# A two-tower attention pooling kernel: bias matmuls ahead of layer 2's crossed part, first masks made in SBUF, weight groups sent whole

## The chip, the core and the metric

The kernel runs on one core of a Trainium2 chip. The metric is device time in microseconds for one execution, the median of three runs. The core has five instruction streams: TensorE (PE in the profile; PEld is its weight load), VectorE (DVE), ScalarE (ACT), GpSimd (POOL) and SyncE (SP), which here only issues DMAs. An engine's stream runs in order; streams meet through semaphores, on which an instruction waits before it starts. A DMA is issued by the stream it stands in, and lands some microseconds later.

## The reference

For 2048 users, two sequences of 200 tokens of 16 numbers each go through the same attention; its pooled results and three embeddings go through a small network.

```
def din_attention(target, seq, length, p):
    t = jnp.broadcast_to(target[:, None, :], seq.shape)
    inp = jnp.concatenate([t, seq, t - seq, t * seq], axis=-1)
    h = dice(inp @ p['aW1'] + p['ab1'], p['aal1'])          # 64 -> 16
    h = dice(h @ p['aW2'] + p['ab2'], p['aal2'])            # 16 -> 8
    score = (h @ p['aW3'] + p['ab3'])[..., 0]
    mask = jnp.arange(L, dtype=jnp.int32)[None, :] < length[:, None]
    score = jnp.where(mask, score, 0.0)
    return jnp.einsum('bl,bld->bd', score, seq)

emb = jnp.concatenate([user_emb, pool1, target1_emb, pool2, target2_emb], axis=1)
return mlp(emb, p)                                          # 80 -> 32 -> 16 -> 1
```

`dice(x, a)` is `p*x + (1-p)*a*x` with `p = sigmoid(x)`. All is float32.

## The kernel before

The 4096 sequences are worked off in `NT` = 64 tiles of 64. A tile's tokens are `X` (819 KB, 128 partitions). Since the target is the same for a sequence's 200 tokens, the first layer's product with target, token, difference and product is folded into one weight matrix per user (`Wc`, made by POOL in `user_weights`) and one bias per user. The weights must stand in a block form `W`: SP spreads them, for a group of `TW` = 3 tiles at once, with 8 DMAs of 36 KB from `Wc` to `W` (`spread_weights`, four of them to a half). The biases go to DRAM once, as three bf16 parts, and come back for each group into `cb1` and `cb2` with 4 small DMAs (`load_biases`, two to a part). On TensorE a bias is added by a matmul of these rows with a constant, `hot`.

The masks (token index < length) are made by VectorE in `Mc`, stored to DRAM, and come back spread over eight partitions for two tiles at once (`load_masks`, `M2`). POOL multiplies the second layer's result by the mask (`Hm`, line 664).

The stages are pipelined in slots, one tile per slot. In slot s TensorE does, in this order: the crossed half of layer 2 of tile s-1 (line 743, into `x2`), layer 1 of tile s in a narrow first half (bias at 710, tokens at 717, into `x1`), the rest of layer 2 (755, 743, 764), the wide second half of layer 1 (727, 734), and the score of tile s-2 (773, 779). ScalarE activates each half of layer 1 (line 401; semaphore `silu1_done`) and layer 2 (line 411), VectorE gates layer 2 (line 578; `h2_done`) and pools the scores with the tokens (line 586; `ttr_done`, which also frees `X`'s buffer; there are `RX` = 6). Slots 0 to 2 stand in the code one by one, slots 3 to 62 are a loop of ten turns of six slots on TensorE, the rest again one by one. The other engines have no loop.

The waits for a slot's loads (`wait_for_loads`: tokens, and at every third tile weights and biases) stand one slot early, between the wide half and the score:

```
                layer1_wide(s, 1)
                if TW <= s + 1 < NT:
                    wait_for_loads(s + 1, turn)
            if s >= 2:
                ...
                score(t)
```

SP's order for slot s is a loop of its own: masks for two tiles at even s (waits for a score), tokens of tile s+3 (waits for `ttr_done`), at s = 3k the first half of the next group's weights (waits for `x2_done`) and its first two bias loads, at s = 3k+1 the second halves, then at most one late parameter load.

## Time and profile before

| | us |
|---|---|
| runs (three) | 404.42 median, 402.31 to 408.6 |
| profiled execution, its own time | 407.22 |
| its span, first to last instruction | 405.4 |
| TensorE busy (share of the span) | 330.1 (81%) |
| VectorE / ScalarE / GpSimd busy | 250.3 / 173.3 / 179.3 |
| granted TensorE clock, mean | 0.945 |

The span is what the trace covers. A busy TensorE is not TensorE at its peak, since the ends of matmuls are modelled. In the rows below a line number is that of the kernel before, `<-` names what an operation reads, and the brackets at a row's end say how long the engine was idle before it and what it is thought to have waited for.

### The profile page before, as it was taken

What the parts mean: (1) busy time and instruction counts of PE and PEld (TensorE: products, weight loads), DVE (VectorE), ACT (ScalarE), POOL (GpSimd) and SP (SyncE); (2) the same over time, 40 slices, a digit from 0 to 9 for tenths busy, and PEclk for the clock granted to TensorE, in tenths of its full rate; (3) what the DMA queues carried; (4) which work ended last, traced back from release to release, by engine and by line L of the source; (5) the groups of instructions that cost most, each with busy time, mean ns of one, the idle gap of its engine ahead of it and who ended that gap; (6) DMA issues with size and microseconds to landing.
All of it is one profiled execution on the core that took longest, in us unless ns stands there. A gap on an engine that the chain in (4) does not pass through costs nothing.

```text
span 405.4 us, 21261 instructions
## 1 busy us (share of the span) xinstructions
PE 330.1 (81%) x9058; PEld 213.8 (53%) x9058; DVE 250.3 (62%) x1250; ACT 173.3 (43%) x279; POOL 179.3 (44%) x205
## 2 busy tenths in 40 slices
PE   4671496789689799798799979979879979989964
PEld 3440254456366466465456645646556646656642
DVE  5861254467477567586657756737666757767762
ACT  1442053445355255455535535535435555555521
POOL 2606046255255545635655546535553562342420
PEclk9997589999899899999989999989999999999995
DMA  6539926747667767777857777766686786784000
GB/s 176 186 64 300 299 51 195 212 143 228 177 166 214 223 207 225 224 209 210 225 172 219 226 213 198 208 203 198 202 222 187 236 244 180 233 254 135 6 2 1
DMA packets 51409, 75.76 MB, mean 187 GB/s; under 512 B 36384, under 2 KB 38832, under 8 KB 51376
## 3 DMA queue, kind: packets, MB, share of 16 engines
q1 hardware_dynamic: 50512, 74.92, 63.7%
q10 hardware_dynamic: 864, 0.47, 0.6%
q8 instruction: 13, 0.21, 0.2%
q14 instruction: 20, 0.16, 0.1%
HBM read 67.12 MB, written 2.24 MB: 171 GB/s over the span
## 4 chain that ended last, share of the span: by engine, by line
PE 43%; SPq 21%; DMA 15%; DVE 9%; issue 8%; POOL 2%; ACT 0%; ACTq 0%; DVEq 0%; POOLq 0%
SPq L266 13%; PE x L743 8%; PE sc L779 8%; DMA cb<-bias_parts 7%; PE x L717 7%; DMA W<-Wc 6%; DVE junk L586 6%; PE x L764 5%; PE x L734 4%; PE sc L773 4%; SPq L256 3%; SPq L250 2%; POOL Hm L664 2%; PE x L710 2%; PE x L727 2%
## 5 line engine op out<-in xcount | busy, mean ns | idle before, releaser
L664 POOL TENSOR_TENSOR Hm<-H,M 128x800 f32<-128x800 f32 x64 | 110.2, 1722 | 195.0 <-issue 89.0
L586 DVE CUSTOM_DVE_ANT_0 junk<-sc,X 128x200 f32<-128x200 f32 x512 | 151.6, 362 | 61.2 <-PE sc L779 61.2
L401 ACT ACTIVATE G<-x 128x800 f32<-128x800 f32 x128 | 107.3, 838 | 169.4 <-PE x L717 163.1
L578 DVE SCALAR_TENSOR_TENSOR H<-x,ratio,G 128x400 f32<-128x400 f32 x128 | 75.2, 629 | 79.8 <-ACT G L411 79.8
L743 PE MATMUL x<-X,W 64*32 64x200 f32 x2048 | 82.7, 358 | 9.8 <-issue 6.3
L743 PEld LDWEIGHTS x<-X,W 64*32 64x32 f32 x2048 | 46.0, 143 | 54.7 <-issue 51.4
L411 ACT ACTIVATE G<-x 128x400 f32<-128x400 f32 x128 | 57.5, 501 | 34.3 <-PE x L764 34.3
L717 PE MATMUL x<-X,W 64*32 64x200 f32 x2048 | 66.3, 354 | 1.2 <-issue 1.2
L764 PE MATMUL x<-G,BD 64*32 64x400 f32 x1024 | 63.9, 503 | 1.7 <-issue 1.7
L779 PE MATMUL sc<-Hm,W3s 32*64 32x400 f32 x1024 | 57.7, 515 | 0.0
L773 PE MATMUL sc<-M,b3s 32*64 32x400 bf16 x512 | 24.3, 355 | 40.8 <-DMA cb<-bias_parts 14.3
L734 PE MATMUL x<-X,W 64*64 64x200 f32 x1024 | 54.9, 332 | 0.0
L717 PEld LDWEIGHTS x<-X,W 64*32 64x32 f32 x2048 | 50.9, 140 | 4.5 <-issue 1.5
L734 PEld LDWEIGHTS x<-X,W 64*64 64x64 f32 x1024 | 45.7, 193 | 0.3
L586 DVE DVE_READ_ACCUMULATOR2_ANT pooled<- 128x1 f32 x512 | 42.6, 83 | 0.0
L773 PEld LDWEIGHTS sc<-M,b3s 32*64 32x64 bf16 x512 | 8.5, 101 | 56.7 <-issue 55.4
L627 POOL TENSOR_TENSOR Wt<-tT,Dall 128x192 f32<-128x192 f32 x64 | 33.8, 528 | 5.7 <-DVE BDc L509 5.7
L631 POOL TENSOR_TENSOR Wc<-Wt,Dall 128x192 f32<-128x192 f32 x64 | 33.5, 524 | 5.0
L755 PE MATMUL x<-hot,cb 64*32 64x400 bf16 x512 | 29.8, 341 | 3.7 <-issue 3.5
L727 PEld LDWEIGHTS x<-hot,cb 64*64 64x64 bf16 x256 | 7.3, 103 | 43.5 <-issue 40.5
L710 PE MATMUL x<-hot,cb 64*32 64x400 bf16 x512 | 27.0, 353 | 2.3 <-DMA cb<-C3a 2.1
L764 PEld LDWEIGHTS x<-G,BD 64*32 64x32 f32 x1024 | 26.7, 109 | 2.9 <-issue 2.4
(97 smaller groups left out, 139.1 us busy)
## 6 DMA issues: line engine op xcount, KB each, us to landing
X<-in_tokens_t SPq DMA_DIRECT2D x64, 800.0 KB, 5.7
M<-mask_rows SPq DMA_DIRECT2D x32, 400.0 KB, 4.5
W<-Wc SPq DMA_DIRECT2D x160, 36.0 KB
mask_rows<-Mc SPq DMA_DIRECT2D x2, 700.0 KB
cb<-bias_parts SPq DMA_DIRECT2D x42, 4.5 KB
cb<-bias_parts SPq DMA_DIRECT2D x40, 9.0 KB
bias_parts<-C3a SPq DMA_DIRECT2D x2, 192.0 KB, 3.1
big<-in_cbig ACTq DMA_DIRECT2D x1, 333.5 KB, 4.0
```

Source lines behind the costliest of these rows:

```text
L266: sp.dma_start(W[16 * g:16 * g + 16, k, 0:ts, :, g % 4].rearrange("p t m n -> p (t m) n"), Wc[16 * g:16 * g + 16, group % RS, 0:ts].rearra ...
L401: nc.scalar.activation(G1[:, s % 2, a].rearrange("p (n m) -> p n m", n=2), x1[:, :, 0:W2C], ACT.Silu).then_inc(silu1_done, 1)
L411: nc.scalar.activation(G2[:, t % 2, b * W2C:b * W2C + W2C], x2[:, b, 0:W2C], ACT.Silu).then_inc(silu2_done, 1)
L578: nc.vector.scalar_tensor_tensor(out=H2[:, t % 2, half], in0=x2[:, b, 0:W2C], scalar=ratio[:, A_2:A_2 + 1], in1=G2[:, t % 2, half], op0=AL ...
L586: last = nc.vector.tensor_tensor_reduce(out=junk[:, u], in0=sc[:, 2 * c + a, b * L:b * L + L], in1=X[:, t % RX, u * L:u * L + L], scale=1. ...
L664: nc.gpsimd.tensor_tensor(Hm[:, t % 2], H2[:, t % 2], M2[:, t // TM % RM, t % TM], ALU.mult).then_inc(hm_done, 1)
L717: last = mm(x1[at:at + 32, r, c * L:c * L + L], weights(t, r, u, m, m + 1), X[64 * r:64 * r + 64, t % RX, u * L:u * L + L], start=False, s ...
L734: last = mm(x1[64 * b:64 * b + 64, r, c * L:c * L + L], weights(t, r, u, 0, 2), X[64 * r:64 * r + 64, t % RX, u * L:u * L + L], start=Fals ...
L743: last = mm(x2[32 * q:32 * q + 32, b, r * L:r * L + L], weights(t, r, u, 2, 3), X[64 * r:64 * r + 64, t % RX, u * L:u * L + L], skip_group ...
L764: last = mm(x2[32 * q:32 * q + 32, b, 0:W2C].rearrange("p (r l) -> p r l", r=2), BD2[64 * b:64 * b + 64, :], G1[64 * b:64 * b + 64, t % 2, ...
L773: mm(sc[64 * r:64 * r + 64, q, 0:W2C].rearrange("p (b l) -> p b l", b=2), b3s[32 * q:32 * q + 32, :], M2[32 * q:32 * q + 32, t // TM % RM, ...
L779: last = mm(sc[64 * r:64 * r + 64, q, 0:W2C].rearrange("p (b l) -> p b l", b=2), W3s[32 * q:32 * q + 32, :], Hm[32 * q:32 * q + 32, t % 2, ...
```

## The change

It changes the order on TensorE and SP and how the first four masks come about.

- **Weight groups whole.** At s = 3k SP issues both halves of the next group's weights and all four bias loads; at s = 3k+1 nothing of a group.
- **Bias matmuls first.** Layer 1's narrow half is cut in two. Its bias matmuls (`layer1_bias`) now begin the slot, ahead of layer 2's crossed part; they wait for the activation that empties `x1` and, at every third tile, for the biases.
- **Waits for loads at layer 1.** The waits for tokens and weights stand ahead of the narrow half's token matmuls of the same slot, no longer ahead of the score before.
- **First masks in SBUF.** The first `M_DIRECT` = 4 tiles' masks are written by VectorE straight into `M2`. For that their lengths are loaded once more (`lens8`), spread over the partitions by two TensorE matmuls, and picked out by VectorE. The store of all masks to DRAM is one pair of DMAs, issued after VectorE has finished its second slot, and the first load of masks is that of tiles 4 and 5.
- **Small ones.** Tokens of tile 3 are loaded earlier, those of 4 and 5 ahead of the mask store; ScalarE issues the load of `big` ahead of that of `k8`; the split of layer 2's biases into three parts takes four VectorE steps, not eight.

```diff
+M_DIRECT = 2 * TM
             sp.wait_ge(bias2_stored, 16)
             load_biases(0, 1)
+            load_x(3)
+            for half in range(2):
+                spread_weights(1, half)
+            for part in range(2):
+                load_biases(1, part)
+            for t in range(4, RX):
+                load_x(t)
             sp.wait_ge(mask_ready, 1)
             for c in range(2):
-                sp.dma_start(mask_dram[c].rearrange("n t m -> t n m")[0:8],
-                             Mc[c:16:2].rearrange("p a g b m -> p (a g) (b m)")).then_inc(mask_stored, 16)
-            spread_weights(1, 0)
-            sp.wait_ge(mask_stored, 32)
-            for group in range(2):
-                load_masks(group)
-            for t in range(3, 5):
-                load_x(t)
-            spread_weights(1, 1)
-            for part in range(2):
-                load_biases(1, part)
-            for c in range(2):
-                sp.dma_start(mask_dram[c].rearrange("n t m -> t n m")[8:],
-                             Mc[16 + c:P:2].rearrange("p a g b m -> p (a g) (b m)")).then_inc(mask_stored, 16)
+                sp.dma_start(mask_dram[c].rearrange("n t m -> t n m"),
+                             Mc[c:P:2].rearrange("p a g b m -> p (a g) (b m)")).then_inc(mask_stored, 16)
...
-                    if s + TM == 8:
-                        sp.wait_ge(mask_stored, 64)
+                    if s + TM == M_DIRECT:
+                        sp.wait_ge(mask_stored, 32)
                     load_masks(s // TM + 1)
...
-                group, half = s // TW + 1, s % TW
-                if 2 <= group and group * TW < NT and half < 2:
-                    if half == 0:
-                        sp.wait_ge(x2_done, s)
-                    spread_weights(group, half)
-                    load_biases(group, half)
+                group = s // TW + 1
+                if s % TW == 0 and 2 <= group and group * TW < NT:
+                    sp.wait_ge(x2_done, s)
+                    for half in range(2):
+                        spread_weights(group, half)
+                    for half in range(2):
+                        load_biases(group, half)
...
+            act.dma_start(big[:], cbig).then_inc(big_in, 16)
             act.dma_start(k8[:],
                           params[0:8, K_W8:K_W8 + 3].unsqueeze(0).to_broadcast([16, 8, 3])).then_inc(k8_in, 16)
-            act.dma_start(big[:], cbig).then_inc(big_in, 16)
...
+            def first_mask(t):
+                for b in range(2):
+                    for r in range(2):
+                        last = nc.vector.tensor_scalar(
+                            M2[:, t // TM, t % TM, (2 * b + r) * L:(2 * b + r) * L + L], iota[:],
+                            lens_at[:, b, t, r:r + 1], None, ALU.is_lt)
+                last.then_inc(first_masks, 1)
...
-            masks(1, 4).then_inc(mask_ready, 1)
+            for t in range(2):
+                first_mask(t)
...
+            for t in range(2, M_DIRECT):
+                first_mask(t)
+            masks(1, 2)
...
+                if s == 1:
+                    masks(2, 3)
+                if s == 2:
+                    masks(3, 4).then_inc(mask_ready, 1)
...
-                pool.wait_ge(m_in[t // TM % RM], 16 * (t // TM // RM + 1))
+                if t < M_DIRECT:
+                    pool.wait_ge(first_masks, t + 1)
+                else:
+                    pool.wait_ge(m_in[t // TM % RM], 16 * loads_of_masks(t // TM))
...
             def slot(s, turn=None):
+                if s < NT:
+                    evacuated = count(2 * s, turn, 12)
+                    loads(s, turn)
+                    first_wait(turn)
+                    wait_for_biases(s, turn)
+                    if s == 0:
+                        pe.wait_ge(lens_taken, 2)
+                    else:
+                        pe.wait_ge(silu1_done, evacuated)
+                    layer1_bias(s, 0)
                 if 1 <= s <= NT:
...
                     layer2_crossed(t)
                 if s < NT:
-                    evacuated = count(2 * s, turn, 12)
                     first_wait(turn)
-                    if s < TW:
-                        wait_for_loads(s)
-                        pe.wait_ge(first_w, s + 1)
-                    if s >= 1:
-                        pe.wait_ge(silu1_done, evacuated)
+                    wait_for_tokens(s, turn)
                     layer1_narrow(s, 0)
...
                     layer1_wide(s, 1)
-                    if TW <= s + 1 < NT:
-                        wait_for_loads(s + 1, turn)
```

On TensorE, in the loop, from the wide half of a slot whose successor begins a group, to that successor's narrow half; `cb_in`, `w_in` and `x_in` are the loads of biases, weights and tokens, `hot_in` a wait long satisfied. Before:

```order
L734 MATMUL x<-X,W 64x200 x8
L773 MATMUL sc<-M,b3s 64x400 [waits cb_in0,ttr_done,w_in0,hm_done,x_in0,hot_in]
L773 MATMUL sc<-M,b3s 64x400 x7
L779 MATMUL sc<-Hm,W3s 64x400 x8
L833 ISA
L743 MATMUL x<-X,W 32x200 [waits h2_done,hot_in]
L743 MATMUL x<-X,W 32x200 x7
L710 MATMUL x<-hot,cb 32x400 [waits silu1_done,hot_in]
L710 MATMUL x<-hot,cb 32x400 x7
L717 MATMUL x<-X,W 32x200 x16
```

And the same place now:

```order
L779 MATMUL x<-X,W 64x200 x8
L818 MATMUL sc<-M,b3s 64x400 [waits hm_done,ttr_done]
L818 MATMUL sc<-M,b3s 64x400 x7
L824 MATMUL sc<-Hm,W3s 64x400 x8
L878 ISA
L753 MATMUL x<-hot,cb 32x400 [waits silu1_done,cb_in0,hot_in]
L753 MATMUL x<-hot,cb 32x400 x7
L788 MATMUL x<-X,W 32x200 [waits h2_done,hot_in]
L788 MATMUL x<-X,W 32x200 x7
L762 MATMUL x<-X,W 32x200 [waits w_in0,x_in0,hot_in]
L762 MATMUL x<-X,W 32x200 x15
```

The score lost the three waits for loads; the bias matmuls, with the wait for biases, moved ahead of the crossed ones, and the waits for weights and tokens stand behind both.

On SP, from slot 3k (here k = 3, ahead of which the mask load is due) to the tokens after it; `x2_done` comes from TensorE's layer 2, `ttr_done` from VectorE's pooling, `sc_done` from the score. Before:

```order
L250 DMA X<-in_tokens_t 128x1600 [waits ttr_done] x2
L266 DMA W<-Wc 16x9x64 [waits wc_ready,x2_done]
L266 DMA W<-Wc 16x9x64 x3
L256 DMA cb<-bias_parts 6x1x768 x2
L272 DMA M<-mask_rows 128x1x1600 [waits sc_done]
L250 DMA X<-in_tokens_t 128x1600 [waits ttr_done]
L266 DMA W<-Wc 16x9x64 [waits wc_ready]
L266 DMA W<-Wc 16x9x64 x3
L259 DMA cb<-bias_parts 6x384 x2
```

And now:

```order
L263 DMA X<-in_tokens_t 128x1600 [waits ttr_done] x2
L279 DMA W<-Wc 16x9x64 [waits wc_ready,x2_done]
L279 DMA W<-Wc 16x9x64 x3
L279 DMA W<-Wc 16x9x64 [waits wc_ready]
L279 DMA W<-Wc 16x9x64 x3
L269 DMA cb<-bias_parts 6x1x768 x2
L272 DMA cb<-bias_parts 6x384 x2
L285 DMA M<-mask_rows 128x1x1600 [waits sc_done]
L263 DMA X<-in_tokens_t 128x1600 [waits ttr_done]
```

The second half of the weights and the last two bias loads moved ahead of the mask load and of the token load, whose waits now come behind the whole group.

At the start, SP goes from the second layer's first biases to slot 3 as follows. Now:

```order
L272 DMA cb<-bias_parts 6x384 [waits bias2_stored]
L263 DMA X<-in_tokens_t 128x1600
L279 DMA W<-Wc 16x9x64 [waits wc_ready]
L269 DMA cb<-bias_parts 6x1x768 x2
L263 DMA X<-in_tokens_t 128x1600 x2
L352 DMA mask_rows<-Mc 64x8x800 [waits mask_ready]
L285 DMA M<-mask_rows 128x1x1600 [waits mask_stored]
L279 DMA W<-Wc 16x9x64 [waits wc_ready,x2_done]
```

(rows that only repeat are left out). Before, the first store of masks stood ahead of all weights of group 1; now the only one stands behind them and ahead of the weights of group 2.

## Rows read from the trace of the kernel before

**Rows 1.** Timeline, the score's first matmuls: start, us, engine, line, operation, idle before.

```profile
40.90 0.56 PE L773 MATMUL sc<-M,b3s 32*64 32x400 bf16 x8 [8.83 <-DMA W<-Wc]
...
86.99 0.38 PE L773 MATMUL sc<-M,b3s 32*64 32x400 bf16 x8
...
138.15 0.38 PE L773 MATMUL sc<-M,b3s 32*64 32x400 bf16 x8 [2.93 <-POOL Hm L664]
...
186.01 0.38 PE L773 MATMUL sc<-M,b3s 32*64 32x400 bf16 x8 [1.07 <-DMA cb<-bias_parts]
190.60 0.38 PE L773 MATMUL sc<-M,b3s 32*64 32x400 bf16 x8
195.29 0.38 PE L773 MATMUL sc<-M,b3s 32*64 32x400 bf16 x8
203.07 0.38 PE L773 MATMUL sc<-M,b3s 32*64 32x400 bf16 x8 [3.03 <-POOL Hm L664]
...
378.10 0.38 PE L773 MATMUL sc<-M,b3s 32*64 32x400 bf16 x8
```

**Rows 2.** Timeline of SP's queue, 190 to 200 us: one group's loads.

```profile
190.03 2.52 SPq L266 DMA_DIRECT2D W<-Wc  x4
192.60 1.32 SPq L256 DMA_DIRECT2D cb<-bias_parts  x2
...
195.02 0.59 SPq L250 DMA_DIRECT2D X<-in_tokens_t  x1
195.66 2.96 SPq L266 DMA_DIRECT2D W<-Wc  x4
198.66 0.82 SPq L259 DMA_DIRECT2D cb<-bias_parts  x2
```

**Rows 3.** Chain of waits: shortest and longest landing of a bias load (start, us).

```profile
99.87 4.20 DMA cb<-bias_parts
...
151.89 2.21 DMA cb<-bias_parts
```

**Rows 4.** Timeline, the end of a slot without waits and the next one's first weights.

```profile
190.75 0.84 ACT L401 ACTIVATE G<-x 128x800 f32<-128x800 f32 x1
190.79 0.85 PE L779 MATMUL sc<-Hm,W3s 32*64 32x400 f32 x16
191.65 0.28 PEld L743 LDWEIGHTS x<-X,W 64*32 64x32 f32 x16 [0.70 <-issue]
```

**Rows 5.** Timeline, the start: slots 0 to 9.

```profile
12.05 0.17 DVE L508 COPY Dall<-x 128x24 f32<-128x24 f32 x1
...
18.58 0.84 ACT L401 ACTIVATE G<-x 128x800 f32<-128x800 f32 x1 [1.55 <-PE x L717]
...
19.47 0.13 PEld L727 LDWEIGHTS x<-hot,cb 64*64 64x64 bf16 x4 [1.70 <-ACT G L401]
19.75 4.44 DVE L473 TENSOR_SCALAR Mc<-iota,lensf 128x200 bf16<-128x200 bf16 x24
...
36.18 1.74 SPq L342 DMA_DIRECT2D mask_rows<-Mc  x2
...
48.41 0.93 PE L743 MATMUL x<-X,W 64*32 64x200 f32 x16 [5.59 <-issue]
...
68.79 0.60 PE L743 MATMUL x<-X,W 64*32 64x200 f32 x16
...
88.06 0.60 PE L743 MATMUL x<-X,W 64*32 64x200 f32 x16
```

**Rows 6.** DMA issues: size of one, median us from issue to landing.

```profile
X<-in_tokens_t SPq DMA_DIRECT2D x64, 800.0 KB, 5.7
```

**Rows 7.** Windows: busy us of each engine (instructions), granted clock, DMA share, GB/s.

```profile
40.00:50.00 10.00, 3.50 (x64) 1.90 (x72) 2.38 (x16) 0.00 (x0) 0.75 (x2) 0.50 0.96 314
...
150.00:200.00 50.00, 45.52 (x1384) 30.56 (x1376) 35.69 (x189) 24.90 (x39) 27.26 (x30) 1.00 0.76 224
```

**Rows 8.** The page's costliest groups: VectorE's products of one score (mean ns of one).

```profile
L586 DVE CUSTOM_DVE_ANT_0 junk<-sc,X 128x200 f32<-128x200 f32 x512 | 151.6, 362 | 61.2 <-PE sc L779 61.2
```

87 lines of the change are left out of this document (58 added, 29 removed).

## The prediction

> **What bounds the kernel now.** I read the score's rows first, because the score is the last thing TensorE does in a slot and because the waits for the next tile's loads stand ahead of it in the code. [rows 1] are these rows. The reader should see two distances. Between 190.60 and 195.29 nothing waits: a slot is 4.69 us, call it 4.68. From the score at 86.99 to the one at 378.10 there are 54 slots in 291.11 us, 5.39 each. At 4.68 they would be 252.7, so 38.4 us in this stretch are not work. Every third score carries a wait, as at 138.15 (2.93 us), 186.01 (1.07) and 203.07 (3.03). The profile puts the wait at 203.07 down to POOL's masked product. By the code that cannot be: the product awaited is that of two tiles back, a whole slot old. The other thing awaited there is a group's weights and biases.
>
> Then I read SP's queue up to that wait, [rows 2]. SP issues in order. The first half of the group's weights leaves at 190.03 (4 in 2.52 us), two bias loads at 192.60 (1.32). The second half stands behind a mask load and the next token load (195.02), which waits for VectorE to free its buffer, so it leaves only at 195.66, and the last bias load ends at 198.66 + 0.82 = 199.48. TensorE wanted it at 203.07 - 3.03 = 200.04 and got it at 203.07, 3.6 us after its issue. In the chain of waits such a landing takes 2.21 to 4.20 us [rows 3]. So the bound is no engine: it is the place of the second half in SP's queue.
>
> In [rows 4] the clean slot's own order is seen: the score ends at 190.79 + 0.85 = 191.64 and the crossed matmuls of layer 2 load at 191.65; ScalarE's activation ends at 190.75 + 0.84 = 191.59. TensorE has no idle time to fill there.
>
> The start is a second loss [rows 1, 5]: the first score begins at 40.90 after 8.83 us of wait, so TensorE was ready at 32.07; then the loop is entered with 5.59 us in which nothing shown is awaited (48.41), which I take to be the fetch of the loop's code, as in no later turn such a gap stands.
>
> **The change part by part.**
>
> *Weight groups whole.* All 8 weight loads and 4 bias loads now go out at s = 3k. Measured from the slot's start (the crossed matmuls, at 187.0 in the slot of 190.03, one clean slot of 4.68 before 191.65) the first leaves at +3.0. Eight take 2 x 2.55 = 5.1, the biases 1.32 + 0.82 = 2.14: issue ends at +10.3. With a landing of 2.2 to 4.2, TensorE can go on at +12.5 to +14.5 [rows 2, 3]. The next group starts at 3 x 4.68 = +14.04. I take a landing near the short end, because the long ones had an 800 KB token load a few microseconds ahead of them and now the last such load is 7 us older. So the 38.4 us go, less a remainder: 0 (12.5) to 0.46 x 18 groups = 8 us; I take 3.
>
> *Queued behind the block.* The two other token loads of the group stand behind it now: the first leaves at about +10.9 instead of +8.0 (195.02 - 187.0). It lands 5.7 us later at the median [rows 6], at +16.6; its tile starts at 4 x 4.68 = +18.7 and needs it half a microsecond after that. Cover 2.6 us, so nothing; without cover each microsecond of lateness costs 18. Mask loads move similarly and have more than a slot of cover. The 1.32 and 0.82 of issue are not new, only moved.
>
> *Waits for loads at layer 1.* The bias wait moves behind the score (1.05 us later), those for tokens and weights behind bias and crossed matmuls too. This gives a late load 1.0 to 1.6 us of cover; it is already in the +14.04, so I book no more.
>
> *Bias matmuls first.* TensorE's slot now begins by waiting for the activation (191.59) where it waited for the gate. The wake-up after an activation was 19.47 - (18.58 + 0.84) = 0.05 us [rows 5]: 191.64, the moment the score ends. The same 8 + 16 + 32 matmuls follow. Lower bound: the slot behind a short wait, 186.01 to 190.60, took 4.59 [rows 1], 0.1 less, as its gate had long been done. Upper bound: a wake-up of 0.2 instead of 0.05, 0.15 more. Per slot -0.1 to +0.15, 60 slots: -6 to +9; I take 0, as 191.59 + 0.05 and 191.64 coincide.
>
> *First masks in SBUF.* The first four masks need no store and no load, so the first score starts at about 32 instead of 40.90. Added work: one small load of lengths behind two others, two TensorE and four small VectorE operations. The nearest row for these is a small copy of 0.17 us [rows 5], so six of them are 1.0 us if all lay on the path; below, they are hidden (VectorE works ahead of TensorE there). Against it stand the swap of ScalarE's first two loads and four instead of eight steps in the second bias split, which I cannot price closer than some tenths each. From -1 to +1; I book 0.
>
> *The start's sum.* Loop entry at 32 + 1.0 (score) + 0 to 5.6 (the gap, from none to all of it) = 33.0 to 38.6 instead of 48.41. What is late next: the mask store now stands on SP ahead of group 2's weights and is issued only when VectorE has finished the last mask rows, behind the first score's products: 33.0 + 8 x 0.362 [rows 8] + 8 x 4.44 / 24 [rows 5] = 37.4. Two stores of 0.82 MB at the 314 GB/s of the stretch 40 to 50 [rows 7] take 5.2, beside or behind 1.74 of issue, so they are in at 42.6 to 44.3. Then a mask and a token load (0.59 each, as at 195.02), weights 5.1 and biases 2.14, 8.4 us of issue, and a landing of 2.2 to 4.2: 53.2 to 56.9. TensorE comes to slot 6 at 33.0 to 38.6 + 14 to 20.4 (three clean slots; the 20.38 between 48.41 and 68.79 hold other gaps, a wait for weights and a slow slot) = 47 to 59. So slot 6 starts at 53.2 to 59 instead of 68.79; I take 56.3, about the middle, 12.5 earlier. Slots 6 to 8 (68.79 to 88.06, [rows 5]) I leave as they are.
>
> *Sum*, against the profiled execution's span of 405.4: -12.5 - 38.4 + 3 = 357.5. Around the span lie 407.22 - 405.4 = 1.8, so 359.3. The median of the runs, 404.42, is 0.993 of that execution's 407.22; 359.3 becomes **357 us**.
>
> **One rule weighed.** By [rows 2] the 12 small loads go as fast as SP issues them, 7.25 us. The Trainium skill (DMA: Bandwidth & Descriptors, section Bandwidth) calls transfers under 64 KB dominated by descriptors and lists 0.95 us of engine time for 64 KB and 0.68 for 4 KB. An estimate from that page, 8 x 0.8 + 4 x 0.7 = 9.2 us one after another, is 2 us more than the issue; the biases would be late by about 0.5 to 0.7 and the sum would be some 11 us higher, near 368. The rows do not show such a queue behind four weight loads, but none shows eight.
>
> **The rivals.**
>
> *The loads stay late.* Landing stays at 4.2 us or above under the higher DMA share. That share is 0.76 over 150 to 200 [rows 7]; at 4.68 instead of 5.39 us a slot it becomes 0.76 x 5.39 / 4.68 = 0.88. At 5.2 us each group is 1.4 late: 18 x 1.4 = 25, less the 3 booked, and 357 + 22 = 379. With half the stalls left it is 357 + 16 = 373. For it: the engines get busier. Against it: no token load is right in front.
>
> *The activation's wait takes over.* If TensorE wakes 0.2 us after the activation instead of 0.05, each slot grows by some 0.15: 60 x 0.15 = 9, 366. Against it stands the one uncovered row.
>
> *It moves little.* The late thing is another, for instance the landing is set by the DMA engines, whatever the order. Then only the start gains: 404 - 12 = 392, or with 6 back, 398.
>
> *The other side: tokens starve.* The block pushes the group's second token load to +10.9. If it lands over 8.3 us after its issue, each 1 us more costs 18 us. The gain of 50 us is eaten at 8.3 + 2.8 = 11.1 us, and at 11.6 the kernel takes 357 + 3.3 x 18 = 416. Against it: the median is 5.7 and the DMA moved 314 GB/s where it was full, at which two token loads (0.82 MB each) and a mask (0.41) take 6.5.
>
> **How the numbers follow.** My forecast, 348 to 364: 0.66. Loads late or the activation's wait, 364 to 385: 0.23. Little, 385 to 412: 0.07, of which 0.02 below 396. Starved, over 412: 0.04. 2% of 404 is 8 us, about what a measurement of this kernel can tell from no change. Faster by more than that: 0.66 + 0.23 + 0.02 = 0.91; within it 0.05; slower 0.04. The low end is the sum with the earliest start (3 less), no remainder (3) and half of the 6 of the slots: 348; the high end takes in half the stalls, 374. Both leave out about 2 in 10.
>
> **What will show it.** Right: scores 4.6 to 4.75 us apart through the middle; no wait for W or cb longer than 0.5 us; SP's eight weight loads in one run of 5.1 us; the first score near 32, slot 6 at 54 to 58; granted clock at full from there on. Wrong: a wait every third slot now ahead of the bias or narrow matmuls (loads late), ahead of the narrow ones in slots 3k + 1 (tokens starve), or an even 4.8 to 4.9 us with the first bias load a steady time behind the activation. The forecast falls if SP or the DMA engines, not the place in the queue, set when a group lands.

## The result, and the profile after

| us | before | after |
|---|---|---|
| median of the runs compared | 403.37 (4 runs, 401.18 to 408.6) | 357.09 (4 runs, 356.32 to 358.52) |
| profiled execution, its own time | 407.22 | 357.17 |
| its span | 405.4 | 355.3 |
| score of tile 6 begins | 86.99 | 73.78 |
| from there to the score of tile 60 | 291.11 | 254.18 |
| from there to the end of the span | 27.3 | 27.3 |

The changed kernel takes 0.8873 of the time before, 95% interval 0.8816 to 0.893; this compares fast runs alone (of before, the 408.6 is a slow one), so it is not the quotient of the two medians. The prediction was 357, with a range of 348 to 374. Of the 50.1 us that the span lost, 13.2 lie ahead of tile 6's score, 36.9 between the scores of tiles 6 and 60, and none behind them.

Not all of the 36.9 is waiting. Between the two scores of before, 17 waits at the score's row add up to 29.9 us. Most of the rest is work behind the longest of them that ran at the lower of TensorE's two clock levels. The granted clock behind the wait of 3.31 that ends at 104.41, then that of the middle of the changed kernel (windows: us, busy us of each engine, granted clock, DMA share, GB/s):

```profile
104.60:107.90 3.30, 3.30 (x72) 1.55 (x67) 1.59 (x11) 0.00 (x0) 0.26 (x1) 0.50 0.19 33
```

```profile
75.00:328.00 253.00, 248.69 (x7544) 164.78 (x7546) 191.94 (x981) 138.18 (x215) 141.29 (x153) 1.00 0.81 236
```

Before, the granted clock is 0.97 on average over 87 to 378 us; by that some 0.03 x 291 = 9 us are lost to the clock, an estimate. Where a long wait goes, the slow slot behind it goes too.

The page of the changed kernel: its first lines, the chain that ended last, and one DMA row (what is loaded, size of one, median us from issue to landing).

```profile
span 355.3 us, 21246 instructions
PE 322.7 (91%) x9062; PEld 210.7 (59%) x9062; DVE 256.0 (72%) x1267; ACT 173.2 (49%) x279; POOL 180.2 (51%) x206
...
PE 90%; issue 4%; DVE 1%; DMA 1%; ACT 1%; ACTq 0%; DVEq 0%
...
X<-in_tokens_t SPq DMA_DIRECT2D x64, 800.0 KB, 6.6
```

The chain was 43% TensorE, 21% SP's queue and 15% DMA before. Now it is 90% TensorE: no load of tokens, weights or biases stands among its rows any more, although a token load takes 6.6 us at the median instead of 5.7 [rows 6].

The timeline of TensorE in the changed kernel: the score's first matmuls (L818, which answer to [rows 1]), the first bias matmuls of slot 6 (L753, at 56.56), and the three rows of the loop's first turn with over 1 us of idle time for which nothing shown is awaited.

```profile
33.04 0.38 PE L818 MATMUL sc<-M,b3s 32*64 32x400 bf16 x8
...
38.45 0.53 PE L753 MATMUL x<-hot,cb 64*32 64x400 bf16 x8 [4.37 <-issue]
...
53.67 0.86 PE L809 MATMUL x<-G,BD 64*32 64x400 f32 x4 [1.81 <-issue]
...
56.56 0.36 PE L753 MATMUL x<-hot,cb 64*32 64x400 bf16 x8
...
64.97 0.35 PE L800 MATMUL x<-hot,cb 64*32 64x400 bf16 x4 [1.95 <-issue]
...
73.78 0.38 PE L818 MATMUL sc<-M,b3s 32*64 32x400 bf16 x8
...
196.35 0.38 PE L818 MATMUL sc<-M,b3s 32*64 32x400 bf16 x8
201.04 0.38 PE L818 MATMUL sc<-M,b3s 32*64 32x400 bf16 x8
205.73 0.38 PE L818 MATMUL sc<-M,b3s 32*64 32x400 bf16 x8
...
327.96 0.38 PE L818 MATMUL sc<-M,b3s 32*64 32x400 bf16 x8
```

From 73.78 to 327.96 no row waits for a load. Scores are 4.68 to 4.70 us apart, except once in each turn of the loop (4.78) and one of 4.92.

One group in the changed kernel: TensorE's first bias matmuls of the slot in which the group is issued, SP's queue (compare [rows 2]), and the bias matmuls three slots later that use it.

```profile
89.06 0.36 PE L753 MATMUL x<-hot,cb 64*32 64x400 bf16 x8
```

```profile
91.96 5.21 SPq L279 DMA_DIRECT2D W<-Wc  x8
97.21 1.36 SPq L269 DMA_DIRECT2D cb<-bias_parts  x2
98.62 0.81 SPq L272 DMA_DIRECT2D cb<-bias_parts  x2
```

```profile
103.13 0.36 PE L753 MATMUL x<-hot,cb 64*32 64x400 bf16 x8
```

Counted from the slot's start at 89.06, issue begins at +2.90 and ends at +10.37; the biases are wanted at +14.07. The prediction had +3.0, +10.3 and +14.04.

When the biases land can be read from the times at which the semaphore rises that TensorE waits for. For this group it rises for the last time at 101.90, which is 2.82 us after the start of the last issue (99.08), at +12.84, and 1.2 us before the use. Over the 17 groups used in slots 12 to 60 a landing takes 1.3 to 2.8 us, lies at +11.3 to +12.8, and comes 1.2 to 3.0 us ahead of the use. Before, the landings in the chain took 2.21 to 4.20 [rows 3]. So whole groups not only leave earlier, they also land faster.

The end of a clean slot in the changed kernel, as [rows 4] of before: the activation, the score, the next slot's first weight load.

```profile
196.50 0.84 ACT L411 ACTIVATE G<-x 128x800 f32<-128x800 f32 x1
```

```profile
196.55 0.85 PE L824 MATMUL sc<-Hm,W3s 32*64 32x400 f32 x16
```

```profile
197.45 0.14 PEld L753 LDWEIGHTS x<-hot,cb 64*32 64x32 bf16 x8 [0.75 <-issue]
```

The activation ends at 197.34 and the score at 197.40; the bias weights load at 197.45. Whichever of the two is waited for, the slot is as long as before.

### The profile page after: what moved, and what is told of

Its sections match the earlier page's. It is cut to its first block, busy times and chain, and to the rows that moved or that the text cites. A ratio compares the mean times of both kernels' runs of the same rounds, so it can differ in the third digit from the quotient of the medians.

```text
span 355.3 us, 21246 instructions
## 1 busy us (share of the span) xinstructions
PE 322.7 (91%) x9062; PEld 210.7 (59%) x9062; DVE 256.0 (72%) x1267; ACT 173.2 (49%) x279; POOL 180.2 (51%) x206
## 4 chain that ended last, share of the span: by engine, by line
PE 90%; issue 4%; DVE 1%; DMA 1%; ACT 1%; ACTq 0%; DVEq 0%
PE x L788 14%; PE x L762 13%; PE x L779 13%; PE x L809 13%; PE sc L824 12%; PE x L753 7%; PE sc L818 6%; PE x L772 5%; PE x L800 3%; DVE junk L616 1%; DMA k<-in_params 1%; PE x L850 1%; ACT G L411 1%; PE sc L725 1%; PE x L739 1%
## 5 line engine op out<-in xcount | busy, mean ns | idle before, releaser
L788 PE MATMUL x<-X,W 64*32 64x200 f32 x2048 | 78.4, 344 | 0.0
L762 PE MATMUL x<-X,W 64*32 64x200 f32 x2048 | 60.3, 339 | 0.0
L779 PE MATMUL x<-X,W 64*64 64x200 f32 x1024 | 55.8, 337 | 0.0
L824 PE MATMUL sc<-Hm,W3s 32*64 32x400 f32 x1024 | 54.6, 494 | 0.0
L788 PEld LDWEIGHTS x<-X,W 64*32 64x32 f32 x2048 | 46.7, 141 | 2.1 <-DVE H L608 0.7
L762 PEld LDWEIGHTS x<-X,W 64*32 64x32 f32 x2048 | 45.9, 137 | 1.6 <-issue 0.4
L753 PEld LDWEIGHTS x<-hot,cb 64*32 64x32 bf16 x512 | 9.0, 89 | 54.8 <-issue 53.5
L753 PE MATMUL x<-hot,cb 64*32 64x400 bf16 x512 | 23.8, 346 | 13.1 <-issue 6.2
L809 PEld LDWEIGHTS x<-G,BD 64*32 64x32 f32 x1024 | 26.7, 109 | 2.9 <-issue 2.5
L800 PE MATMUL x<-hot,cb 64*32 64x400 bf16 x512 | 26.2, 336 | 2.1 <-issue 1.9
L772 PE MATMUL x<-hot,cb 64*64 64x400 bf16 x256 | 23.8, 362 | 1.0 <-ACT G L411 1.0
```

The lines of the kernel that those rows point to most:

```text
L753: mm(x1[at:at + 32, r, 0:W2C], cb1[64 * r:64 * r + 64, t // TC % RC, t % TC, col:col + 32], hot[64 * r:64 * r + 64, :], start=True, stop=F ...
L762: last = mm(x1[at:at + 32, r, c * L:c * L + L], weights(t, r, u, m, m + 1), X[64 * r:64 * r + 64, t % RX, u * L:u * L + L], start=False, s ...
L772: mm(x1[64 * b:64 * b + 64, r, 0:W2C], cb1[64 * r:64 * r + 64, t // TC % RC, t % TC, col:col + 64], hot[64 * r:64 * r + 64, :], start=True ...
L779: last = mm(x1[64 * b:64 * b + 64, r, c * L:c * L + L], weights(t, r, u, 0, 2), X[64 * r:64 * r + 64, t % RX, u * L:u * L + L], start=Fals ...
L788: last = mm(x2[32 * q:32 * q + 32, b, r * L:r * L + L], weights(t, r, u, 2, 3), X[64 * r:64 * r + 64, t % RX, u * L:u * L + L], skip_group ...
L809: last = mm(x2[32 * q:32 * q + 32, b, 0:W2C].rearrange("p (r l) -> p r l", r=2), BD2[64 * b:64 * b + 64, :], G1[64 * b:64 * b + 64, t % 2, ...
```

## The experiments

e1 and e2 are the kernel before with one part of the change, e3 is made from e9 and e11 from e4, the others are the changed kernel with an edit. "Middle" is the time from the score of tile 6 to that of tile 60. The first three columns are of the profiled execution, in us.

| kernel | first score | score of tile 6 | middle | median us | ratio to before (95%) |
|---|---|---|---|---|---|
| before | 40.90 | 86.99 | 291.11 | 403.37 | |
| changed | 33.04 | 73.78 | 254.18 | 357.09 | 0.8873 (0.8816 to 0.893) |
| e1 whole groups alone | 41.01 | 82.83 | 254.61 | 368.24 | 0.9168 (0.910 to 0.9235) |
| e2 waits at layer 1 alone | 34.60 | 79.34 | 264.43 | 372.38 | 0.9246 (0.9178 to 0.9313) |
| e3 start alone | 31.06 | 76.94 | 288.88 | 393.65 | 0.9738 (0.9625 to 0.9852) |
| e5 all but whole groups | 31.25 | 75.50 | 265.03 | 368.48 | 0.9166 (0.9106 to 0.9227) |
| e9 whole groups and start | 30.62 | 73.25 | 254.03 | 356.65 | 0.8789 (0.8684 to 0.8893) |
| e4 all but bias-first | 29.30 | 70.91 | 253.29 | 353.13 | 0.8737 (0.8677 to 0.8797) |
| e12 bias-first from slot 3 on | 30.55 | 72.69 | 254.38 | 357.14 | 0.8842 (0.8791 to 0.8893) |
| e6 all masks early | 32.01 | 75.44 | 254.28 | 358.76 | 0.8869 (0.8794 to 0.8943) |
| e7 three more loads | 32.08 | 74.96 | 260.06 | 364.47 | 0.8993 (0.892 to 0.9065) |
| e10 tokens 4 and 5 later | 32.15 | 77.91 | 254.38 | 362.02 | 0.8968 (0.8901 to 0.9034) |

### Which part brings it: e1, e2, e3, e5, e9

**e1: whole groups alone**, in the kernel before.

```diff
-                group, half = s // TW + 1, s % TW
-                if 2 <= group and group * TW < NT and half < 2:
-                    if half == 0:
-                        sp.wait_ge(x2_done, s)
-                    spread_weights(group, half)
-                    load_biases(group, half)
+                group = s // TW + 1
+                if s % TW == 0 and 2 <= group and group * TW < NT:
+                    sp.wait_ge(x2_done, s)
+                    for half in range(2):
+                        spread_weights(group, half)
+                    for half in range(2):
+                        load_biases(group, half)
```

> The kernel before, with one part of the change: SP issues a whole weight group and its four bias loads at s = 3k. The waits for loads still stand ahead of the score, the bias matmuls behind the crossed ones, the start is as before. Theory (the loss is the second half's place in SP's queue): first score near 41 as before, then nearly all of the 38.4 us of waits in the middle go. The last bias load is issued by +10.3 after the slot's start and lands at +12.5 to +14.5, the wait ahead of the score asks for it at +13.0, so a short wait may stay, 0 to 1.5 us at each group, about 0.5 on average: 404 - 38 + 9 = 375 us, 368 to 382. Rival (the place of the wait is what counts, not the queue): the loads still arrive too late for a wait one slot early, 390 us or more. Rival (the start is what counts): 395 or more.

368.24 us. The middle is 254.61, as short as with everything. What remains of TensorE's waits for loads in the waits of e1 (engine, who, for what: us in total, times, longest):

```profile
PE sc L774 <- DMA W<-Wc: 9.2, 1, 9.2
...
PE sc L774 <- DMA cb<-bias_parts: 1.1, 2, 0.5
```

The 9.2 is the wait at the first score, which belongs to the start. So the place of the second half in SP's queue was the cause of the middle's stalls, and moving it alone takes them away.

**e2: waits at layer 1 alone**, in the kernel before.

```diff
                     first_wait(turn)
+                    wait_for_loads(s, turn)
                     if s < TW:
-                        wait_for_loads(s)
                         pe.wait_ge(first_w, s + 1)
...
-                    if TW <= s + 1 < NT:
-                        wait_for_loads(s + 1, turn)
```

> The kernel before, with the waits for tokens, weights and biases moved from ahead of the previous score to ahead of layer 1's own matmuls (bias matmuls still behind the crossed ones), SP's halves and the start as before. Theory (queue): the loads come as late as ever, but each of the 18 waits in the middle has 1.05 us of score and 0.6 of crossed matmuls as cover, so of waits of 0.3 to 3.3 us those under 1.6 vanish and those of 2 to 3 shrink to about 1; the slow slots behind long waits go too: 38 us become 8 to 14, 404 - 26 = 378, 368 to 390. Rival (cover is all): nothing is left, 366. Rival (the loads move later along with the faster slots, since SP is released by TensorE's and VectorE's progress): gain under 15, 390 or more.

372.38 us: the middle loses 26.7 us by this alone, though the loads leave as late as before. A score no longer stands behind the wait. TensorE's waits in e2:

```profile
PE x L710 <- DMA cb<-bias_parts: 6.7, 7, 1.6
```

Of two groups now only one is late. **e1 and e2 reach most of the same gain by two ways**: one sends the loads earlier, the other asks for them later. Alone they are worth 35.1 and 31.0 us (4.2 and 7.7 of it ahead of tile 6), together with the start only 46.3.

**e5: the changed kernel without whole groups**, the diff of e1 turned round.

> The changed kernel with only SP's halves as in the kernel before (second half and two bias loads at s = 3k + 1). Theory (queue): waits come back at every third slot, now ahead of the bias or narrow matmuls, with 1 us of cover: 0.5 to 1.5 us at 18 groups, 357 + 12 = 369, 362 to 380. Rival (the waits' new place alone has solved it): 357 to 359.

368.48 us, middle 265.03. Its waits:

```profile
PE x L752 <- DMA cb<-bias_parts: 14.2, 10, 2.7
```

So in the changed kernel whole groups are still worth 10.9 us of the middle, and the moved waits cannot replace them.

**e9: whole groups and the start, waits and bias order as before.** In the changed kernel the bias matmuls go back behind the crossed part and the waits ahead of the score.

```diff
-                    wait_for_biases(s, turn)
...
-                    layer1_bias(s, 0)
                 if 1 <= s <= NT:
...
                     layer2_crossed(t)
                 if s < NT:
...
+                    layer1_bias(s, 0)
                     layer1_narrow(s, 0)
...
                     layer1_wide(s, 1)
+                    if TW <= s + 1 < NT:
+                        first_wait(turn)
+                        wait_for_biases(s + 1, turn)
+                        wait_for_tokens(s + 1, turn)
```

> The changed kernel with the waits for loads ahead of the score again and the bias matmuls behind the crossed ones: whole groups and the new start are left. From the runs so far the middle stretch (score of tile 6 to score of tile 60) is 291.1 us before, 254.6 with whole groups alone, and the score of tile 6 comes at 87.0 before and 76.9 with the start alone. Theory: the two add, the waits' place adds nothing in the middle once groups are whole: tile 6 at 75 to 77, middle 254 to 256, in all 357 to 361. Rival: the waits' place is needed too, middle 258 or more, 363 or more.

356.65 us, the changed kernel's time. Tile 6 comes at 73.25, earlier than the theory's 75 to 77; the middle, 254.03, is in its range. Once groups are whole, waits at layer 1 and bias-first together add nothing.

**e3: the start alone**, e9 without whole groups.

> The changed kernel with SP's halves, the waits ahead of the score and the bias matmuls behind the crossed ones as in the kernel before: what is left of the change is the start (first masks in SBUF, order of the first loads, one mask store, the swap of ScalarE's loads). Theory: the start alone is worth 12.5 us, and the waits in the middle stay: 391, 387 to 396. First score near 33, or up to 8 later, as here the wait ahead of it still asks for group 1's loads. Rival (the start's gain is given back by the mask store standing ahead of group 2): 398 or more.

393.65 us, 9.7 less than before; the score of tile 6 comes 10.05 earlier, the middle is 2.2 shorter. Its waits:

```profile
PE sc L817 <- DMA cb<-bias_parts: 22.7, 14, 2.9
```

The stalls of every third slot stay.

### Bias-first: e4 and e12

**e4: the changed kernel with the bias matmuls back behind the crossed part**, waits at layer 1 kept.

```diff
-                    first_wait(turn)
-                    wait_for_biases(s, turn)
-                    if s == 0:
-                        pe.wait_ge(lens_taken, 2)
-                    else:
-                        pe.wait_ge(silu1_done, evacuated)
-                    layer1_bias(s, 0)
                 if 1 <= s <= NT:
...
                     layer2_crossed(t)
                 if s < NT:
+                    first_wait(turn)
+                    wait_for_biases(s, turn)
...
+                    layer1_bias(s, 0)
```

> The changed kernel with the bias matmuls behind the crossed ones as before (all waits for loads still at layer 1, ahead of the bias matmuls). Theory (nothing to fill: score, activation and gate end within 0.1 us of each other): the clean slot stays at 4.68 to 4.70 and the time at 357, 355.5 to 358.5. Rival (bias first fills a gap while the gate runs): 0.1 us a slot more, 363. Rival (the activation's wait at the slot's start costs): 0.1 less a slot, 351.

353.13 us (352.43 to 355.75 in six runs): the fastest kernel here, 4.0 us below the changed one, and the intervals of their ratios do not meet. Bias-first loses time, which the theory (355.5 to 358.5) did not allow for; nor is it the rival's 0.1 us in every slot. In the profiled executions 0.9 us of it lies in the middle (in e4 the turn's first slot takes 4.68 like the rest, not 4.78) and 2.9 ahead of tile 6; another 1.0 lies behind tile 60, where the runs of this table scatter between 26.2 and 27.4 whatever the order. The loop's entry is short in e4, and a later slot waits for tokens:

```profile
32.52 0.60 PE L788 MATMUL x<-X,W 64*32 64x200 f32 x16 [2.18 <-issue]
...
61.47 0.94 PE L762 MATMUL x<-X,W 64*32 64x200 f32 x32 [2.54 <-DMA X<-in_tokens_t]
```

TensorE's clock has a part in this start. These are the 32 token matmuls of slot 1 in the changed kernel and in e4, and the windows of 5 us from the end of the entry's gap in the same two:

```profile
23.28 1.58 PE L762 MATMUL x<-X,W 64*32 64x200 f32 x32
```

```profile
21.62 0.96 PE L762 MATMUL x<-X,W 64*32 64x200 f32 x32
```

```profile
38.40:43.40 5.00, 4.95 (x116) 3.11 (x116) 0.48 (x3) 1.60 (x3) 0.00 (x0) 0.69 0.69 254
```

```profile
32.50:37.50 5.00, 3.97 (x123) 2.86 (x123) 3.82 (x14) 2.57 (x4) 2.19 (x5) 1.00 0.78 306
```

Behind the gap of 4.37 us the granted clock is 0.69; behind that of 2.18 it stays at 1.00 (but it is 0.66 behind e10's 2.40, over 35.6 to 40.6, so the gap's length alone does not decide it). At the end of the gap e4 is 5.9 us ahead (38.45 - 32.52): 3.7 had been gained by the first score, 2.2 are the shorter gap. The wait for tokens and other gaps take 3.1 of it back by tile 6.

**e12: bias-first only from slot 3 on**, slots 0 to 2 in the old order.

```diff
                 if s < NT:
                     evacuated = count(2 * s, turn, 12)
                     loads(s, turn)
+                if TW <= s < NT:
                     first_wait(turn)
...
+                    if s < TW:
+                        wait_for_biases(s, turn)
...
+                        layer1_bias(s, 0)
```

> The changed kernel with bias matmuls first only from slot 3 on, in the loop and behind it; slots 0 to 2 keep the order of the kernel before (layer 2's crossed part, bias, layer 1). Bias-first costs about 4 us as a whole (357.1 against 353.1 us without it). Theory (about 3 us of that lies in the first three slots, where the bias matmuls wait for an eviction and hold up layer 2's crossed part, and 0.9 us at the ends of the loop's turns): 353.5 to 355 us, first score at 29 to 30.5 us, middle from slot 6 to slot 60 still 254.2 us. Rival (the first slots' difference is chance of the clock there, not the order): 356 to 358 us, first score at 32 to 33.5 us.

357.14 us, as the changed kernel, not the 353.5 to 355 of the theory. The first score does come at 30.55, 2.5 earlier, but 1.1 of that is left at tile 6: the gap at the loop's entry (below) is 4.77 in e12 and 2.18 in e4. So the old order in the first three slots is not enough. The rival, chance of the clock, is right in part: in slots 0 to 2 the orders of e12 and e4 are the same, yet slot 1's 32 token matmuls take 1.58 us in e12 and 0.96 in e4, and e4's first score comes 1.25 earlier. Why the work speeds up earlier in e4 is not shown. The 0.1 us at the turn's start cannot be the order alone either, since e2, without bias-first, has slots of 4.80 there. And the entry is not the order's own: e9 has the old order too, and a gap of 5.57. What sets its length is shown with e6 and e10.

### How near the loads are: e7

**e7: three small loads ahead of each group's biases.**

```diff
                     for half in range(2):
                         spread_weights(group, half)
+                    for d in range(3):
+                        sp.dma_start(scratch[:, group, d], params[0:16, 0:9]).then_inc(extra_in, 16)
                     for half in range(2):
                         load_biases(group, half)
```

> The changed kernel with three small loads (16 rows of 36 bytes, to a buffer nobody reads) issued ahead of each group's bias loads, in each of the 20 groups. Nothing of the computation is left out. It measures how near the biases land to their use: in the changed kernel the last bias load is issued about 6.7 us after the eight weight loads began and TensorE uses it a group (three slots of 4.69 us, 14.07 us) after the slot in which they were issued. Each extra load delays the biases by one issue, about 0.65 us, so 1.95 us a group. Theory (the prediction's sum, in which the landing lies near +12.5 and the use at +14.04, cover some 1.5 to 2 us): TensorE is held back by 0 to 0.7 us a group, 357 to 372 us, likeliest 362. Rival 1 (the cover is larger than the prediction thought, since the waits were moved behind score): no change, 356 to 358.5 us. Rival 2 (landing is already the limit): 1.95 us in each of 18 groups in the middle, 390 to 396 us.

364.47 us, the middle 260.06: 5.9 us for 18 groups. Waits come back, but only in one of two groups. SP's queue and TensorE's row of such a group in e7, and two landings out of its chain of waits (start, us):

```profile
98.45 1.51 SPq L372 DMA_DIRECT2D scratch<-in_params  x3
100.01 1.37 SPq L271 DMA_DIRECT2D cb<-bias_parts  x2
101.42 0.81 SPq L274 DMA_DIRECT2D cb<-bias_parts  x2
```

```profile
105.46 0.36 PE L758 MATMUL x<-hot,cb 64*32 64x400 bf16 x8 [1.23 <-DMA cb<-bias_parts]
```

```profile
101.88 3.49 DMA cb<-bias_parts
...
248.01 2.32 DMA cb<-bias_parts
```

The three loads hold the biases back by 100.01 - 98.45 = 1.56 us. Seven rows of the middle wait, 0.45 to 1.23 each, all at the start of a turn. The landings of the seven are 2.32 to 3.49, the middle one 3.20. The wait ends with the landing: 101.88 + 3.49 = 105.37, and the matmuls start at 105.46.

The cover of the changed kernel is not what is left of the delay, 1.56 - 1.23 = 0.3 us. Held back, the last load also lands more slowly: in the group of the rows above the landing takes 3.49 us, in the same group of the changed kernel 2.82, and there it is in 1.2 us ahead of its use. The margin of the change in the middle is these 1.2 us of its tightest group, about two SP issues.

### The start: e6 and e10

**e6: all masks made ahead of VectorE's first slot**, so that the mask store leaves earlier.

```diff
-            masks(1, 2)
+            masks(1, 4).then_inc(mask_ready, 1)
...
-                if s == 1:
-                    masks(2, 3)
-                if s == 2:
-                    masks(3, 4).then_inc(mask_ready, 1)
```

> The changed kernel with all mask rows made by VectorE ahead of its slots (16 operations earlier), so that the mask store goes out several us sooner. My forecast had slot 6 set by the mask store or by TensorE's own way, whichever is later; the trace shows no wait for a load there. Theory (TensorE's way, with its code gaps): tile 6's score stays at 73 to 75, time 356 to 358. Rival (the store does hold slots 3 to 6, through the DMA engines or SP): tile 6 comes 2 to 4 us sooner, 353 to 355. Rival (VectorE's first gate is late): 358 to 360.

358.76 us. The store is issued at 30.05 instead of 38.75, yet tile 6's score comes at 75.44 instead of 73.78. Both miss the theory (73 to 75, 356 to 358). The total lies in the range of the rival that names VectorE's first gate, but the first score, 32.01, is not late; the gap at the loop's entry grew from 4.37 to 7.23 us:

```profile
40.36 0.53 PE L749 MATMUL x<-hot,cb 64*32 64x400 bf16 x8 [7.23 <-issue]
```

**e10: tokens 4 and 5 held back until three slots of layer 1 are evacuated**, so that less moves while TensorE enters its loop.

```diff
+            sp.wait_ge(l1_done, 7)
             for t in range(4, RX):
                 load_x(t)
             sp.wait_ge(mask_ready, 1)
```

> The changed kernel with the loads of tokens 4 and 5 (800 KB each) held on SyncE's queue until layer 1's first three slots are evacuated, so that the queues hold less when TensorE enters its loop at about 34 us. Theory (the 4.37 us gap at the loop's entry is a fetch of code that shares the transfer engines with these loads): the gap shrinks by 1 to 3 us, and slot 4 or 5 waits for its tokens by about as much, so the whole is 355 to 361 us. Rival (the gap has nothing to do with the traffic): the gap stays within 0.5 us of 4.4 us and the late tokens cost what they are late, 358 to 364 us.

362.02 us. TensorE's rows in e10: the loop's entry, and slot 6's biases.

```profile
35.60 0.36 PE L754 MATMUL x<-hot,cb 64*32 64x400 bf16 x8 [2.40 <-issue]
...
60.40 0.53 PE L754 MATMUL x<-hot,cb 64*32 64x400 bf16 x8 [6.26 <-DMA cb<-bias_parts]
```

The entry gap falls by 2.0 us, as the theory said, and slots 4 and 5 do not wait; the total is 1 us above the theory's range for another reason. What is late is slot 6: tokens and mask store now move together, the store lands at 10.6 us instead of 5.1 at the median, and group 2's loads stand behind it on SP. Here the mask store does set slot 6. In the changed kernel it nearly does: the semaphore of slot 6's biases rises for the last time at 56.08, and they are used at 56.56, so the cover there is 0.5 us.

The windows 32 to 36 us of the changed kernel, e6 and e10, in this order (us, busy us of each engine, granted clock, DMA share, GB/s):

```profile
32.00:36.00 4.00, 2.08 (x52) 1.09 (x44) 3.71 (x18) 1.74 (x3) 3.04 (x5) 1.00 0.82 329
```

```profile
32.00:36.00 4.00, 1.13 (x28) 0.40 (x24) 3.26 (x18) 0.91 (x2) 3.41 (x5) 0.98 1.00 297
```

```profile
32.00:36.00 4.00, 1.60 (x48) 0.64 (x48) 4.00 (x22) 1.05 (x2) 2.99 (x5) 1.00 0.04 8
```

With a DMA share of 0.04 the gap is 2.40, with 0.82 it is 4.37, with 1.00 it is 7.23. The instruction queue tells why. Cut into windows of 0.2 us, the trace shows one packet of 16 KB on it near the loop's entry; this is its row in the changed kernel, in the window 35.6 to 35.8 us.

```profile
q8 instruction: 1, 0.02, 29.4%
```

| us | gap begins | that packet moves at (start of its 0.2 us window) | gap ends | packet to end |
|---|---|---|---|---|
| e4 | 30.34 | 29.6 | 32.52 | 2.9 |
| e10 | 33.20 | 32.4 | 35.60 | 3.2 |
| changed | 34.08 | 35.6 | 38.45 | 2.9 |
| e9 | 31.67 | 34.4 | 37.24 | 2.8 |
| before | 42.82 | 45.4 | 48.41 | 3.0 |
| e6 | 33.13 | 37.4 | 40.36 | 3.0 |

In these six TensorE goes on about 3 us after the packet (read in the same way, 2.7 to 3.0 us in e1, e3, e5, e7 and e12, 3.7 in e2); what differs is when the packet moves. Counted from the first score, it moves at +0.3 in e4 and e10, at +2.6 in the changed kernel, +3.8 in e9 and +5.4 in e6. In e10 nothing else moves then, and it goes 0.8 us before TensorE runs out of work. In e6, with mask store and tokens ahead, it goes 4.3 us after. **So the gap is the fetch of the loop's code, and a full set of DMA engines delays it.** In e4 TensorE comes early enough: the packet moves at 29.6, as SP begins to issue tokens 4 and 5 (29.63); in e9, with a first score 1.3 us later, it moves at 34.4, behind them. That is how e4 gains the 2.2 us at the entry.

### A search for more: e8 and e11

**e8: the second half of layer 1 narrow as well**, in the changed kernel, to do without the changes between 32-column and 64-column weights.

```diff
-                    layer1_wide(s, 1)
+                    layer1_bias(s, 1)
+                    layer1_narrow(s, 1)
```

> The changed kernel with layer 1's second half done in the narrow form too (8 bias and 32 token matmuls of 32 columns instead of 4 and 16 of 64). What TensorE then loses is one change of tile shape per slot, layer 2 to the wide half, where its weight loads stand idle 0.65 us. Theory (a change of shape drains the engine): the narrow form's own share in the chain is 0.17 + 0.73 = 0.90 against 0.29 + 0.68 = 0.97, so 0.07 to 0.2 us a slot less: 353 to 345. Rival (that drain is the wait for the activation, 0.11 us after its end, and no gain is to be had): 356 to 358. Rival (32 more weight loads cost): 360 or more.

488.28 us, 1.1958 (1.1803 to 1.2114) of before: a clear miss, 131 us above the changed kernel. From the page of e8, the packets of the instruction queue and the chain:

```profile
q8 instruction: 95, 1.56, 1.4%
...
PE 70%; issue 22%; DMA 2%; ACT 1%; DVE 1%; ACTq 1%; SPq 1%; POOL 1%; DVEq 0%; POOLq 0%
```

The changed kernel has 13 such packets, and 22% of e8's chain is time in which nothing shown is waited for, against 4%: an estimate from the two spans is 107 - 14 = 93 of the 131 us. The mean granted clock is lower too, 0.90 against 0.98. The same row for a stretch of the loop alone, 100 to 150 us of e8 and then 75 to 340 us of the changed kernel:

```profile
q8 instruction: 10, 0.16, 1.5%
```

```profile
q8 instruction: 2, 0.03, 0.0%
```

e8 fetches code all through the loop, the changed kernel does not: its 2 packets are at 330 and 335 us, behind the score of tile 60 (327.96).

**e11: narrow in the odd slots only**, on e4.

```diff
-                    layer1_wide(s, 1)
+                    if s % 2:
+                        layer1_bias(s, 1)
+                        layer1_narrow(s, 1)
+                    else:
+                        layer1_wide(s, 1)
```

> The kernel without bias-first (353.1 us) with the second half of layer 1 narrow in the loop's odd slots only, that is in three slots of a turn of six instead of in all six, which cost 131 us. TensorE's loop turn then holds about 120 more instructions than in the changed kernel instead of about 240 more. Theory (what cost 131 us is that the turn no longer fits where the engine keeps its code, with a threshold between the changed kernel's turn and the all-narrow one): either side of the threshold, with no time between. It fits: 350 to 354 us with 13 to 20 packets on the instruction queue. It doesn't: over 430 us with 80 or more packets. Rival (each narrow second half costs by itself, about 2.3 us a slot): half of the loss, 410 to 420 us, with few packets on the instruction queue.

488.81 us, 1.2054 (1.1954 to 1.2153), with 94 packets:

```profile
q8 instruction: 94, 1.54, 1.5%
```

Half of the added matmuls cost as much as all of them. So it isn't their work; a threshold on the size of the loop's turn fits, and the packets with it. In the trace a turn of the changed kernel has 6 x 140 = 840 matmuls and as many weight loads, one of e11 900, one of e8 960; the threshold lies between 840 and 900. No run adds instructions that do nothing, so that the size alone does it is argued.

## Why the prediction was right, point by point

- **Middle: -38.4 + 3 predicted, -36.9 measured.** The cause is shown by e1, which gets 36.5 of it with this edit alone. The 38.4 were 29.9 of waits and the slow clock behind them; the prediction took both as one and both went. The remainder was 1.5, not 3: 0.1 at the start of each turn and once 0.23, none of it a wait for a load.
- **Landing "near the short end", +12.5.** Right. The biases of the middle land at +11.3 to +12.8. A landing takes 1.3 to 2.8 us from the start of the last issue, shorter than the 2.2 to 4.2 of [rows 3], which were measured behind a token load; the reason given, that no such load stands right in front any more, agrees with this. The smallest cover is 1.2 us, where 14.04 - 12.5 gives 1.5. The remainder booked for late loads was not needed.
- **The rule that was weighed.** By the estimate from the Trainium skill (DMA: Bandwidth & Descriptors, section Bandwidth) the biases would have been 0.5 to 0.7 us late and the sum near 368. The row shows the eight weight loads leaving SP in 5.21 us, and no group is late: the rows' answer held, by 1.2 us in the tightest group.
- **Token loads behind the block: nothing.** Right. The load for which 8.3 us was the limit, the first behind the block, takes 5.6 at the median and 6.3 at most (tiles 10 to 63). The other two of a group became slower, 7.1 and 7.6 at the median, and had the cover for it. The DMA share over 150 to 200 us is 0.82 (0.76 before, [rows 7]); the forecast of 0.88 was somewhat high.
- **Waits at layer 1: "I book no more".** Right beside whole groups, as e9 shows. But the prediction did not see that the step alone takes 26.7 us off the middle (e2): with it in, whole groups are worth 10.9 us there (e5 against the changed kernel), and the 38.4 belongs to the two together.
- **Bias matmuls first: 0, between -6 and +9.** The step that was wrong, within its bounds. It costs about 4 us (e4). The wake-up after the activation, on which the sum rested, is not the reason: it is 197.45 - 197.34 = 0.11 us where the prediction had 0.05, and the score ends at 197.40 in between. 0.9 us lies in the middle, 2.9 ahead of tile 6, where the first score is later, the entry's gap longer and the clock lower. How much of these 2.9 the order causes and how much is chance of the start stays open, since e12, with the old order in the first slots, gains nothing in total. The sum looked at the steady slot only.
- **Start: -12.5 predicted at slot 6, -12.2 measured there, -13.2 at tile 6's score.** First score 33.04 (about 32), slot 6 at 56.56 (56.3) instead of 68.79. The other 1.0 lies in slots 6 to 8, which the prediction left as they were. The gap at the loop's entry stayed, 4.37 us of the 0 to 5.6 allowed, and it is what the prediction took it for, the fetch of the loop's code. Of the two limits set side by side for slot 6, mask store and TensorE's own way, the second decides, but by little: the loads are in 0.5 us before. One sign failed in a small way: the granted clock is 0.50 once more, at 65.5 to 68.8 us, and full from there to 345.
- **From span to median.** The sum gave a profiled execution of 359.3, measured 357.17. It was then multiplied by 0.993, because the profiled execution of before lay above its median; that of the changed kernel does not (357.17 and 357.09). The two errors, 2.1 and 2.3 us, cancel, and the agreement to 0.1 us is partly luck.

## What to carry to other kernels

When a wait stands a steady distance behind the issue of a load, look at the queue it is issued from before the bandwidth: here half of each group was late because it stood behind a load that waited for a buffer. Moving the issue and moving the wait buy the same time, so cost them together and not as two gains. A wait costs more than its length where the granted clock falls behind it. A reordering that is free in the steady slot must also be costed at the loop's entry and at each turn's start, and a loop's body must not be made longer without a look at the instruction queue's packets.

## What was not expected of the hardware

- **A loop's turn has a size from which its code is fetched again in every turn.** From 840 to 900 matmuls a turn, each with its weight load, the kernel goes from 353 to 489 us, with 13 and 94 instruction packets (e4, e11). One such packet is 1.54 MB / 94 = 16.4 KB. The Trainium skill (Runtime: NRT & Kernel Launch, section Instruction fetch mechanics) says that code is fetched in blocks of 16 KiB, with which the packets agree, and that a jump to code outside what is held forces a fetch and a stall, with which e8 and e11 agree. The same section of the Trainium skill calls the crossing from one block to the next in a long kernel mostly hidden; at the loop's entry here it was not, with gaps of 2.18 to 7.23 us.
- **Loads ahead of a fetch of code delay it.** At the loop's entry one packet of 16 KB decides when TensorE goes on, about 3 us after it moved, and token loads issued just ahead of it, or these and a mask store, cost 2 to 5 us (a gap of 2.40 in e10, 4.37 in the changed kernel, 7.23 in e6). From 75 us to the end of the loop there is no such packet in the changed kernel, so the code is kept from turn to turn.
